# Eight transformer phases on one core: norms by halves, a later router, and one W2 product for two slots

## The edit

Norms: variances, the reciprocal root, and the low part are made for each half of the tokens, with a signal for each; the low part of both halves is made by VectorE (half 0 was GpSimd's). Consumers wait for the half that they read.

```diff
 def norm_tensor_vars(pe, k, banks=VAR_BANKS):
     for half in range(2):
         pe.wait_ge(k.squared, half + 1)
...
-    last.then_inc(k.var_ready, 1)
+        last.then_inc(k.var_ready, 1)
 def norm_tensor_rows(pe, k, banks=(2, 3)):
-    pe.wait_ge(k.rstd_ready, 1)
     for half in range(2):
+        pe.wait_ge(k.rstd_ready, half + 1)
...
 def norm_vector_low(dve, k):
-    cols = slice(HALF, 2 * HALF)
-    dve.wait_ge(k.h_hi_ready, 2)
-    dve.tensor_tensor(k.h_lo[:, :, cols], k.cen[:, :, cols], f32(k.h_hi[:, :, cols]), ALU.subtract)\
-        .then_inc(k.h_lo_ready, 1)
+    for half in range(2):
+        cols = slice(half * HALF, (half + 1) * HALF)
+        dve.wait_ge(k.h_hi_ready, half + 1)
+        dve.tensor_tensor(k.h_lo[:, :, cols], k.cen[:, :, cols], f32(k.h_hi[:, :, cols]), ALU.subtract)\
+            .then_inc(k.h_lo_ready, 1)
+def norm_gpsimd(pool, k):
+    for half in range(2):
+        tiles = slice(4 * half, 4 * half + 4)
+        pool.wait_ge(k.var_copied, half + 1)
+        pool.tensor_tensor(k.rstd[:, tiles], k.var[:, tiles], k.minus_half[:, :].to_broadcast([P, 4]), ALU.pow)\
+            .then_inc(k.rstd_ready, 1)
```

```diff
-            pe.wait_ge(k.h_hi_ready, 2)
-            pe.wait_ge(k.h_lo_ready, 2)
             for j in range(units):
                 project(j)
-                if j == 0:
+                if j == 1:
                     route()
-                if j == done_at:
-                    turn_weights()
-                if j >= 1:
-                    add_y(j - 1)
+                    clear_y(0)
+                    if shared:
+                        add_y(0)
+                elif j == 2:
+                    turn_weights()
+                    clear_y(1)
+                    if not shared:
+                        add_y(0)
+                    add_y(1)
+                elif j > 2:
+                    add_y(j - 1)
             add_y(units - 1)
```

```diff
+            for n in range(4):
+                make_row(n)
             pe.wait_ge(parts_ready, 1)
...
+            for n in range(4):
+                make_table(2 * n)
+                make_table(2 * n + 1)
+                make_row(4 + n)
             pe.wait_ge(row_lo_ready, len(rows))
-            def add_y(j, half, n, s):
+            def add_a2(j, n, s):
                 pe.wait_ge(x2_hi_ready, j + 1)
                 pe.wait_ge(x2_lo_ready, j + 1)
-                for c in range(CH):
-                    at = W2 + c * P
-                    mm3(pe, y[c][half], w_hi[s][:, at:at + P], w_lo[s][:, at:at + P], x2_hi[n][:, :], x2_lo[n][:, :],
-                        False, False)
                 need(pe, a2_masked, j)
...
+            def add_y(pair, half, s):
+                pe.wait_ge(sum_hi_ready, pair + 1)
+                pe.wait_ge(sum_lo_ready, pair + 1)
+                for c in range(CH):
+                    at = W2 + c * P
+                    last = mm3(pe, y[c][half], w_hi[s][:, at:at + P], w_lo[s][:, at:at + P], sum_hi[:, :], sum_lo[:, :],
+                               False, False)
                 last.then_inc(y_done, 1)
...
+            def mask_factors(half, n):
+                dve.wait_ge(row_lo_ready, 4 * half + 4)
+                dve.wait_ge(table_copied, 2 + 2 * n)
...
+                        if n == 1:
+                            pair = b * 2 + half
+                            dve.wait_ge(x2_lo_ready, j + 1)
+                            dve.tensor_tensor(act32[1][:, :], act32[0][:, :], act32[1][:, :], ALU.add)\
+                                .then_inc(summed, 1)
...
+                        if static(b) and b == 0 and half == 0:
+                            mask_factors(1, n)
...
-                        if half == 0 and n == 0 and more:
-                            split(b + 1, 1 - s)
+                        if more:
+                            split(b + 1, 1 - s, half * 2 + n)
```

More of the change, by code:

```diff
@@ L105, in norm_tensor_means, with norm_tensor_vars @@
         last.then_inc(k.mean_ready, 1)
-def norm_tensor_vars(pe, k):
+VAR_BANKS = (7, 6)
+def norm_tensor_vars(pe, k, banks=VAR_BANKS):
     for half in range(2):
         pe.wait_ge(k.squared, half + 1)
-        for t in range(half * 4, half * 4 + 4):
+        for t in range(4):
             for c in range(CH):
-                last = pe.matmul(k.bank[7][:, 504 + t:505 + t], k.sq[:, c, t * P:(t + 1) * P], k.mean_w[:, 0:1],
+                at = (half * 4 + t) * P
+                last = pe.matmul(k.bank[banks[half]][:, 508 + t:509 + t], k.sq[:, c, at:at + P], k.mean_w[:, 0:1],
                                  start=(c == 0), stop=(c == CH - 1))
-    last.then_inc(k.var_ready, 1)
+        last.then_inc(k.var_ready, 1)
 def norm_tensor_rows(pe, k, banks=(2, 3)):
-    pe.wait_ge(k.rstd_ready, 1)
     for half in range(2):
+        pe.wait_ge(k.rstd_ready, half + 1)
         for t in range(4):
@@ L443, in project @@
                 pe.wait_ge(w_lo_ready, b + 1)
-                for out, at, ready, free in ((g_ps, 0, g_ready, silu_ready), (u_ps, D, u_ready, gated_ready)):
-                    if j > 0:
+                if j < 2:
+                    pe.wait_ge(k.h_hi_ready, half + 1)
+                    pe.wait_ge(k.h_lo_ready, half + 1)
+                for out, at, ready, free in ((g_ps(j), 0, g_ready, silu_ready), (u_ps(j), D, u_ready, gated_ready)):
+                    if j > 1:
                         pe.wait_ge(free, j)
@@ L461, in route, with clear_y @@
                 last.then_inc(f.logits_ready, 1)
+            def clear_y(half):
+                if half == 1:
+                    pe.wait_ge(silu_ready, 2)
+                    pe.wait_ge(gated_ready, 2)
                 for c in range(CH):
-                    for half in range(2):
-                        pe.matmul(y[c][half][:, :], k.zeros[:, 0:P], k.zeros[:, :], start=True, stop=False)
+                    pe.matmul(y[c][half][:, :], k.zeros[:, 0:P], k.zeros[:, :], start=True, stop=False)
             def turn_weights():
@@ L537, in _ @@
                 gate_of(j)
-                if j == 0:
-                    if not weighted[0]:
-                        high(0)
[L541 to L546, removed]
+                if j == 1:
+                    if shared:
+                        high(1)
+                    score()
+                elif j == 2:
+                    copy_rows()
+                    if not shared:
+                        high(0)
+                        high(1)
+                    high(2)
+                elif j or shared:
                     high(j)
@@ L591, in _ @@
             for j in range(units):
+                if j == 2 and not shared:
+                    weigh(0)
+                    low(0)
                 gate_up(j)
-                if j == 0:
-                    if not weighted[0]:
-                        low(0)
+                if j == 1:
+                    if shared:
+                        low(1)
                     if bias is not None:
@@ L600, in _ @@
                     route_vector(dve, chain, k, f)
[L601 to L604, removed]
+                elif j or shared:
+                    if j == 2 and not shared:
+                        weigh(1)
+                        low(1)
                     if weighted[j]:
@@ L2024, in lora_phase @@
     raw = k.sb("l_raw", [P, WEND], F32)
-    w_hi = [k.sb(f"l_w_hi{s}", [P, WEND], F32R) for s in range(2)]
-    w_lo = [k.sb(f"l_w_lo{s}", [P, WEND], F32R) for s in range(2)]
+    w_hi, w_lo = [k.sb("l_w_hi0", [P, WEND], F32R)], [k.sb("l_w_lo0", [P, WEND], F32R)]
+    routing = k.at
+    w_hi.append(k.sb("l_w_hi1", [P, WEND], F32R))
+    w_lo.append(k.sb("l_w_lo1", [P, WEND], F32R))
     early = k.at
@@ L2031, in lora_phase @@
     late = k.at
-    k.at = early
+    k.at = routing
     rw = k.sb("l_rw", [P, CH, experts], F32)
@@ L2048, in lora_phase @@
     k.cmp_eq = k.sb("l_cmp_eq", [P, TILES * 64], BF16)
+    assert k.at <= early
+    k.at = routing
+    u_hi, u_lo = [k.sb("l_u_hi0", [P, CH, HALF], F32R)], [k.sb("l_u_lo0", [P, CH, HALF], F32R)]
     k.at = early
-    u_hi = k.sb("l_u_hi", [P, CH, TOK], F32R)
-    u_lo = k.sb("l_u_lo", [P, CH, TOK], F32R)
+    u_hi.append(k.sb("l_u_hi1", [P, CH, HALF], F32R))
+    u_lo.append(k.sb("l_u_lo1", [P, CH, HALF], F32R))
     k.at = late
@@ L2054, in lora_phase @@
     u = k.sb("l_u", [P, CH, TOK], F32)
+    diff = u
     loop = k.at
@@ L2057, in lora_phase @@
     masked = k.sb("l_masked", [P, CH, HALF], F32)
-    products = k.at
     x2_hi = [k.sb(f"l_x2_hi{n}", [P, HALF], F32R) for n in range(2)]
     x2_lo = [k.sb(f"l_x2_lo{n}", [P, HALF], F32R) for n in range(2)]
+    k.at = k.ctx32_at
+    sum_hi, sum_lo = k.sb("l_sum_hi", [P, HALF], F32R), k.sb("l_sum_lo", [P, HALF], F32R)
     k.at = loop
     small_raw = k.sb("l_small_raw", [P, SMALL_END], F32)
[L2064 to L2068, removed]
     mask = [k.cen, k.sq]
@@ L2093, in lora_phase @@
     logits_ps = k.bank[7][:, 0:TILES * experts].rearrange("p (t e) -> p t e", e=experts)
```

(177 more changed lines are left out.)

169 lines of the change are left out of this document (106 added, 63 removed).

## The computation

```python
x = x + tanh(g_xattn[0]) * L0_xattn(layernorm(x), ...)   # quantized experts
x = x + tanh(g_ffn[0])   * L0_ffn(layernorm(x), ...)     # 16 experts, top 4, and a shared one
x = x + tanh(g_xattn[1]) * L1_xattn(layernorm(x), ...)
x = x + tanh(g_ffn[1])   * L1_ffn(layernorm(x), ...)     # 8 experts, top 2
x = x + tanh(g_xattn[2]) * L2_xattn(layernorm(x), ...)   # rotary attention
x = x + tanh(g_ffn[2])   * L2_ffn(layernorm(x), ...)     # low-rank experts, top 2
x = x + tanh(g_xattn[3]) * L3_xattn(layernorm(x), ...)
x = x + tanh(g_ffn[3])   * L3_ffn(layernorm(x), ...)     # 16 experts in groups, top 4, shared

def L2_ffn(x):                       # F = 896, 8 experts, rank 32
    rw, sel = top_k(softmax(x @ Wg.T), 2); rw = rw / rw.sum(-1)
    for k in range(2):               # the two slots of a token
        e = sel[:, k]
        x1 = x @ W1.T + (x @ A1[e].T) @ B1[e].T
        x3 = x @ W3.T + (x @ A3[e].T) @ B3[e].T
        x2 = silu(x1) * x3
        out += (x2 @ W2.T + (x2 @ A2[e].T) @ B2[e].T) * rw[:, k]
```

## Where the time went without the edit

| what | value |
|---|---|
| median of three runs | 2000.05 us (1997.1 to 2004.99) |
| the profiled execution, its own time | 2009.0 us |
| its span in the profile | 2007.2 us |
| mean granted clock of TensorE | 0.895 of full speed |
| TensorE matmul busy | 1754.4 us (87%), 9779 instructions |
| TensorE weight load busy | 1427.2 us (71%) |
| VectorE busy | 1175.6 us (59%) |
| ScalarE busy | 813.7 us (41%) |
| GpSimd busy | 471.2 us (23%) |

### Its profile

The page is one execution under the profiler, slowest core; times in us unless marked ns, Lnnn a source line. Parts: engine busy times, 40 slices in busy tenths (PEclk is TensorE's granted clock), DMA queues, the critical chain, the costliest instruction groups (busy, mean ns, idle before and its releaser), DMA issues. The chain is left out here.

```text
span 2007.2 us, 28310 instructions
## 1 busy us (share of the span) xinstructions
PE 1754.4 (87%) x9779; PEld 1427.2 (71%) x9792; DVE 1175.6 (59%) x2346; ACT 813.7 (41%) x1692; POOL 471.2 (23%) x341
## 2 busy tenths in 40 slices
PE   3369988999997999997877876699988999979998
PEld 3357866999996788886544434488868999867886
DVE  4644446888883444445565523655547888645444
ACT  1223336777773333332433422122116666523332
POOL 0011217545541122223200002544520000012221
PEclk7679998999997999999856675799989999969999
DMA  2003322000001121211000010000012000004332
GB/s 78 0 24 122 111 76 88 2 1 2 1 2 32 43 68 58 69 58 51 1 5 3 4 39 16 16 16 32 16 47 80 2 2 2 23 13 140 108 111 69
DMA packets 25580, 81.85 MB, mean 41 GB/s; under 512 B 4794, under 2 KB 5690, under 8 KB 24676
## 3 DMA queue, kind: packets, MB, share of 16 engines
q1 hardware_dynamic: 24724, 78.90, 12.2%
q10 hardware_dynamic: 720, 1.18, 0.2%
HBM read 78.58 MB, written 1.48 MB: 40 GB/s over the span
## 5 line engine op out<-in xcount | busy, mean ns | idle before, releaser
L555 POOL TENSOR_TENSOR f_w_lo<-f_raw,f_w_hi 128x768 fp32r<-128x768 f32 x74 | 139.4, 1884 | 812.6 <-ACT f_w_hi L497 812.6
L78 PE MATMUL psum<-h_hi,f_w_hi 128*128 128x512 f32 x592 | 242.4, 409 | 25.8 <-issue 15.5
L80 PE MATMUL psum<-h_lo,f_w_hi 128*128 128x512 f32 x592 | 239.1, 404 | 0.0
L79 PE MATMUL psum<-h_hi,f_w_lo 128*128 128x512 f32 x592 | 238.6, 403 | 0.0
L573 DVE TENSOR_TENSOR f_gated<-f_silu,psum 128x512 f32<-128x512 f32 x148 | 101.7, 687 | 220.8 <-PE psum L80 220.8
L512 ACT ACTIVATE f_a_hi<-f_act 128x512 fp32r<-128x512 f32 x142 | 89.8, 632 | 326.2 <-DVE f_act L582 326.2
L587 DVE TENSOR_TENSOR f_a_lo<-f_act,f_a_hi 128x512 fp32r<-128x512 f32 x142 | 98.4, 693 | 99.1 <-ACT f_a_hi L512 99.1
L78 PEld LDWEIGHTS psum<-h_hi,f_w_hi 128*128 128x128 f32 x592 | 115.1, 194 | 54.8 <-issue 17.9
L80 PEld LDWEIGHTS psum<-h_lo,f_w_hi 128*128 128x128 f32 x592 | 114.5, 193 | 28.8
L79 PEld LDWEIGHTS psum<-h_hi,f_w_lo 128*128 128x128 f32 x592 | 114.6, 194 | 27.6
L78 PE MATMUL psum<-f_a_hi,f_w_hi 128*128 128x512 f32 x296 | 119.5, 404 | 8.4 <-DVE f_a_lo L587 8.4
(11 more groups left out here) (369 smaller groups left out, 4727.3 us busy)
## 6 DMA issues: line engine op xcount, KB each, us to landing
f_raw<-in_f_w SPq DMA_DIRECT2D x74, 384.0 KB, 3.1
f_spread<-f_stored_rows SPq DMA_DIRECT2D x31, 512.0 KB, 4.4
x_raw<-in_x_w SPq DMA_DIRECT2D x8, 768.0 KB, 4.6
l_raw<-in_l_w SPq DMA_DIRECT2D x7, 768.0 KB, 4.2
x_raw<-in_x_w SPq DMA_DIRECT2D x8, 640.0 KB, 4.4
f_spread<-f_stored_rows SPq DMA_DIRECT2D x4, 448.0 KB, 4.4
f_spread<-f_stored_rows SPq DMA_DIRECT2D x4, 384.0 KB, 4.0
f_spread<-f_stored_rows SPq DMA_DIRECT2D x4, 320.0 KB, 4.1
```

Of the source, the lines that this page charges most:

```text
L78: pe.matmul(out, w_hi, v_hi, start=first, stop=False)
L79: pe.matmul(out, w_lo, v_hi, start=False, stop=False)
L80: return pe.matmul(out, w_hi, v_lo, start=False, stop=last)
L555: pool.tensor_tensor(w_lo[b % 2][:, :], raw[b % 2][:, :], f32(w_hi[b % 2][:, :]), ALU.subtract)\
```

## Expected

The low-rank phase was taken to decide, its loop bound by TensorE (100.00 us busy in 100). Terms 19 + 28 + 17 + 9 + 3 = 76 us took 2000 to 1924 us, range 1896 to 1954.

## On the chip

The kernel now needs 2.9% less time.

The changed kernel takes 1942.24 us, median of four runs (1940.78 to 1947.65), against 2002.52 us of the kernel before in the same series: a ratio of 0.9705, 95% interval 0.9673 to 0.9738, or 60 us less. The profiled execution's span falls from 2007.2 to 1945.9 us. The kernel before varies more than this interval tells: in the two later series its median was 1995.8 and 1994.8 us, with runs from 1987.2 to 2011.5, and against these the gain is some 53 us. Its trace is from an execution of 2009.0 us.

The account below looks back on a forecast made before the run.

Parts of the forecast that it names:

- W2 product: Low-rank loop: W2 made once per pair of slots, not per slot; 84 matmuls fewer, 19 us less.
- the expert order: Expert phases: two units ahead of the logits remove most of TensorE's 10.2 us wait for f_gated; 9 us.
- Tables and rows: Ahead of the low-rank loop: four rows run during the routing wait, mask products partly move into the loop; 50 becomes 22, 28 us less.
- Norms: Norm halves pipelined: half 0's scale and parts overlap the second half's 3.19 us of variances; 2.5 us in seven phases, 17 us.
- The end of the low-rank phase: The low-rank tail, after the loop: gives 3 us.
- The way named to the slower side: Low-rank loop: late pair sum and split on VectorE stall TensorE 5 us in each of 14 pairs; 2015 us, slower 0.02.

## Afterwards

### Why the prediction was right, and which terms of it were wrong

The time, 1942 us, lay within the range forecast (1896 to 1954), 18 us above the 1924 named. The main cause of the measured 60 us is what was taken off the way ahead of the low-rank loop: it fell from 46.0 to 14.9 us. With the whole low-rank phase put back, the kernel took 1978.7 us, 36.5 more (42 by the ratios to the kernel before), and that phase 32.5 us more. The second cause is the norms by halves: putting them back cost 21.2 us (27 by the ratios). Together these are 57.7 us by the medians and 69 by the ratios, so nothing that can be told from the noise is left for the other terms.

That the time fell within the range is in part luck. Of the 76 us forecast, 28 rested on two steps that failed, the W2 product and the expert order; losing these alone would have given 1952 us, at the range's edge. The other two large terms came out some 7 us larger than named (31.1 and 21.2 us for 28 and 17).

Point by point:

- *Tables and rows, 28 us forecast: right, from a stretch read a little too wide.* The forecast took 50 us as the way ahead of the loop, of which the last 6.2 were the loop's. From the turning of the choices to the loop's first matmul the kernel before took 46.0 us (1237.82 to 1283.81) and the changed one 14.9 us (1216.95 to 1231.85): 31.1 us. How it divides among the rows made earlier, the mask products given to VectorE alone, and those moved into the loop, no run separates. Four rows run while VectorE routes, and TensorE's wait for the routing fell from 8.6 to 0.3 us. The mask products that moved into the loop seem to have given back 6.5 us as waits for VectorE in its first units (1.13, 1.02, 1.51, 1.17 and 1.68 us; no run takes them away alone); 5 had been allowed.
- *Norms, 17 us forecast: right in kind, somewhat small.* 21.2 us by the run with the norms put back. In phase 8 the way from the means to the first projection went from 20.51 to 16.41 us. The overlap is another than forecast: scale and parts of the first half were to run beside the second half's variances, but its scale begins at 1700.21, behind their end at 1699.14. Only its root (1695.52 to 1696.53) lies beside them, and the projection still waits 2.62 us for the low part, where it waited 5.22.
- *One W2 product for two slots, 19 us forecast: this step failed.* The matmuls went as counted: TensorE's busy time in the loop fell from 202.8 to 185.0 us. But the loop with its end took 209.1 us before and 208.9 us after. The forecast took a loop in which TensorE was busy for all of 100 us as one that stays so when its units get shorter. The new split in quarters made every block after the first wait for its third quarter, whose low part is made on GpSimd behind a masked sum: 9.5 us in six waits, 1.30 us each in full run. Two runs show it. With W2 applied per slot again five of the six waits vanished, and the phase became only 5.9 us longer and not 18 (the kernel 10.6). With the wait for the third quarter moved 18 matmuls on, the loop was full again, the phase became 11.9 us shorter, and the kernel came to 1933.6 us. Between these two runs the phase differs by 17.8 us (266.8 and 249.0), with one wait of 2.0 left in the longer: so with the wait out of the way one W2 product for two slots earns 16 to 18 us, nearly the forecast 19. Most of what is left of the 17.8 us stands in the first units' waits above.
- *Two units ahead of the logits, 9 us forecast: this step failed.* They were to remove most of the 10.2 us that TensorE waited for the gated product while VectorE routed; these became 11.9 us for the router's weights. With the old order put back the kernel took 1940.2 us, the same within the intervals. The routing chain begins at the logits. A projection moved ahead of them delays the chain (in phase 2 the logits gained only 0.9 of the 3.1 us by which the first projection came earlier) and is then missing as work behind them (18 large matmuls instead of 24).
- *The end of the low-rank phase, 3 us forecast:* from the last slot's product to the next phase 16.1 us before (1477.02 to 1493.11) and 14.7 after (1425.99 to 1440.73), 1.4 us.
- *The way named to the slower side,* a pair's sum coming late on VectorE and stalling TensorE 5 us in each of 14 pairs, at a lower clock: the loop did become bound by what comes late from another engine, but at 1.30 us a block, through the weights' third quarter on GpSimd and not through the sum, and at a granted clock of 1.00 (1280 to 1400 us).

Open is phase 5: 264.3 us in the trace before, 253.5 to 257.5 us in the six others, the one with the old norms among them. The lengths go with the mean granted clock of the phase: 0.71 before, 0.74 with the old norms, 0.72 and 0.73 in the others. Its own code hardly changed, and there is one trace of the kernel before, from one of its longer executions; no run isolates what set the clock.

### What to carry to other kernels

Count a saved matmul only where the next thing that the stage waits for comes early enough; a loop that is 100% busy says nothing of how close the second limit is, so lay the slack of each other engine's chain beside the new length of a unit. When a transfer or a conversion is cut in pieces, cut the wait as well: TensorE should wait for each piece at the first matmul that reads it. Fill a long chain on another engine with work placed behind its start; here, work moved ahead of it gained nothing.

### What the runs showed of the hardware that was not expected

A product of two operands in memory on VectorE waited, in these traces, for a GpSimd operation on memory that was already running. In the changed kernel, both engines in the first units of the loop (start us, us, what):

```profile
1261.26 2.37 POOL L2379 TENSOR_TENSOR l_u<-l_u,l_masked 128x1024 f32<-128x1024 f32 x1 [7.28 <-DVE l_masked L2464]
...
1261.81 2.37 DVE L2481 TENSOR_TENSOR l_act<-l_act,l_weight_row 128x512 f32<-128x512 f32 x1
```

The loop has 28 of these products. The ten with no GpSimd operation beside them took 0.69 us each. The 18 that began while one ran took 0.72 to 2.37 us, and each ended 0.55 us after that operation's end (where two did, the later one's), as here (1263.63 and 1264.18): the price is what is left of GpSimd's operation. It may be a part of the gain ahead of the loop, too, which no run isolates: before, the mask products of 128x512 ran on VectorE and GpSimd side by side and took 1.25 and 1.76 us on VectorE; now VectorE alone multiplies 128x1024, twice as much, in 1.22 us. The Trainium skill, "SBUF — State Buffer", section "SBUF: two separate sides", states that the two engines share a pair of memory ports, held as an exclusive lock, and that an operation of VectorE with two operands in memory can block there against one of GpSimd. The trace agrees, with the 0.55 us behind GpSimd's end in all 18 cases.

Behind a wait for the routing TensorE ran at a lower clock for longer than the wait itself. In phase 2 of the changed kernel TensorE waited 5.15 us and then, from 147 to 159 us, had a granted clock of 0.50 of full speed, the lower of its two levels (1.2 and 2.4 GHz):

```profile
147.00:159.00 12.00, 10.90 (x26) 6.14 (x25) 1.62 (x3) 3.51 (x4) 0.99 (x1) 0.50 0.33 91
160.00:166.00 6.00, 6.00 (x27) 4.84 (x26) 2.84 (x5) 1.36 (x3) 0.00 (x0) 1.00 0.52 169
```

At that level the four matmuls of the weights' product took 3.78 us together; in the kernel before, behind a wait of 4.34 us in the same place, they took 1.98, though its clock in the same window was 0.73 and so fell as well. The two traces whose phase 2 is the changed kernel's code, with W2 per slot and with the third quarter awaited later, had 0.62 and 0.63. That the wait itself lowers the clock is not shown: no run takes it away.
